# Graph attention loop on one core: two message tiles, sums in two halves, the transposed one-hot made by the activation engine

## What was changed

The sums of a step are cut in two: the first four columns are summed at the head of TensorE's step, the other four at its end, after both turns. Messages are made one step earlier, in two tiles in turn, and psS has two banks. The turn of the scan comes ahead of the turn of sta and takes the scan that VectorE makes in the same step from the sta turned the step before. `hot_t` moves from VectorE (one comparison) to ScalarE (a square of the distance, then the positive part of one less that square). The ring has seven slots instead of six.

```diff
-R = 6
+R = 7
-BASE = 5
+BASE = 6
...
+        apart = sb("apart", [P, GE])
+        here = sb("here", [P, z.NCH * P])
-        msg = sb("msg", [P, G, MROW])
+        msg = sb("msg", [P, 2, G, MROW])
-        psW = c.enter_context(nc.psum_tensor("ga_psW", [P, 2, 512], F32))
+        psW = c.enter_context(nc.psum_tensor("ga_psW", [P, 512], F32))
-        psS = c.enter_context(nc.psum_tensor("ga_psS", [P, 512], F32))
+        psS = c.enter_context(nc.psum_tensor("ga_psS", [P, 2, 512], F32))
...
+                v.tensor_scalar(here[:], k.pair_node[:], k.place[:, 0:1], -1.0, ALU.add, ALU.mult)
...
             @block.scalar
...
                     act.activation(sta[:], ring[:, ds(slot(group), G), HC1:HROW], ACT.Identity, bias=k.least[:, 1:2]
                                    ).then_inc(staged, 1)
+                    if not early or t + 3 >= 0:
+
+                        act.wait_ge(spread, now)
+                        act.nop()
+                        act.activation(apart[:], psB[:], ACT.Square, bias=here[:, ds(t + 3, 1)])
+                        act.drain()
+                        act.activation(hot_t[:, (u + 3) % 2, :], apart[:], ACT.Relu, bias=k.ones[:, 0:1], scale=-1.0
+                                       ).then_inc(spent, 1)
...
             @block.tensor
...
+                def sum_up(t, u, part):
+                    for j in part:
+                        o = pe.matmul(psS[:, u % 2, 0:MROW], hot[:, u, j, :], msg[:, u % 2, j, :],
+                                      start=j == 0, stop=j == G - 1)
+                    return o
...
+                    if n0:
+
+                        pe.wait_ge(messages, now)
+                        sum_up(t, u, range(0, G // 2))
                     if n3:
 
                         pe.wait_ge(spent, now)
...
-                    if n3 and not n2:
+                    if n3:
+
                         pe.wait_ge(marked, now)
+                        for j in range(G):
+                            pe.matmul(psX_v[:, j, :], hot[:, (u + 3) % U, j, :], ends[:, j, :], start=True, stop=True)
+                    if n4:
+
+                        pe.wait_ge(scanned, now)
+                        pe.sem_inc(pe_go, 1)
+                        pe.transpose(psI[:, 2 * P:2 * P + GH], scan[:], k.ident[0:GH, 0:GH])
 
                     pe.wait_ge(staged, now)
                     pe.sem_inc(pe_go, 1)
                     pe.transpose(psI[0:GH, 0:P], sta[:].rearrange("p j h -> p (j h)"), k.ident[:]).then_inc(turned, 1)
-                    if n3:
-
-                        pe.wait_ge(marked, now)
-                        for j in range(G):
-                            pe.matmul(psX_v[:, j, :], hot[:, (u + 3) % U, j, :], ends[:, j, :], start=True, stop=True)
-
-                    pe.wait_ge(scanned, now)
-                    pe.sem_inc(pe_go, 1)
-                    pe.transpose(psI[:, 2 * P:2 * P + GH], scan[:], k.ident[0:GH, 0:GH]).then_inc(back, 1)
-                    if not early or t >= 0:
-
-                        pe.wait_ge(messages, now)
-                        for j in range(G):
-                            o = pe.matmul(psS[:, 0:MROW], hot[:, u, j, :], msg[:, j, :], start=j == 0, stop=j == G - 1)
-                        o.then_inc(summed, 1)
+                    if n0:
+                        sum_up(t, u, range(G // 2, G)).then_inc(summed, 1)
...
             @block.vector
...
+                    v.wait_ge(turned, now)
                     if n3:
-
-                        v.wait_ge(back, now)
                         v.tensor_tensor(ends[:], psQ_v, k.last[:, ds(group(3) * G, G)].unsqueeze(2).to_broadcast(
                             [P, G, HEADS]), ALU.mult)
...
-                    if n0:
-                        if before:
-                            add_up(t - 1, block_no(-1))
-                        g = group(0)
-                        v.tensor_tensor(msg[:, :, HC1:], psN[:, 0:REL].unsqueeze(1).to_broadcast([P, G, REL]),
+                    v.tensor_tensor_scan(scan[:], flags[:, ds((group(4) % (2 * G)) * P, P)], psI[0:GH, 0:P], -BIG,
+                                         ALU.add, ALU.max).then_inc(scanned, 1)
+                    if before:
+                        add_up(t - 1, u + 1, block_no(-1))
+                    if n1:
+                        g = group(1)
+                        v.tensor_tensor(msg[:, s1, :, HC1:], psN[:, 0:REL].unsqueeze(1).to_broadcast([P, G, REL]),
                                         k.etf[:, ds(g * G, G)].unsqueeze(2).to_broadcast([P, G, REL]), ALU.is_equal)
 
                         v.wait_ge(weights, now)
...
-                    v.wait_ge(turned, now)
-                    v.tensor_tensor_scan(scan[:], flags[:, ds((group(4) % (2 * G)) * P, P)], psI[0:GH, 0:P], -BIG,
-                                         ALU.add, ALU.max).then_inc(scanned, 1)
-                    if n3:
-                        v.wait_ge(spread, now)
-                        v.tensor_scalar(hot_t[:, (u + 3) % 2, :], psB[:], k.pair_node[:, ds(t + 3, 1)], k.place[:, 0:1],
-                                        ALU.subtract, ALU.is_equal).then_inc(spent, 1)
```

More of the change, by code:

```diff
@@ L960, in attend @@
         psX = c.enter_context(nc.psum_tensor("ga_psX", [P, 512], F32))
-        psS = c.enter_context(nc.psum_tensor("ga_psS", [P, 512], F32))
+        psS = c.enter_context(nc.psum_tensor("ga_psS", [P, 2, 512], F32))
         gathered = [sem(f"gathered{s}") for s in range(R)]
         flagged = [sem(f"flagged{s}") for s in range(2)]
-        ready, room, go, pe_go, staged, turned, scanned, back, spread, spent, marked, maxed = (sem("m_" + x) for x in (
-            "ready", "room", "go", "pe_go", "staged", "turned", "scanned", "back", "spread", "spent", "marked", "maxed"))
+        ready, room, go, pe_go, staged, turned, scanned, spread, spent, marked = (sem("m_" + x) for x in (
+            "ready", "room", "go", "pe_go", "staged", "turned", "scanned", "spread", "spent", "marked"))
         shifts, args, weights, messages, summed = (
@@ L970, in attend @@
         psL_v = psX[:, 2 * P:2 * P + G * A2].rearrange("p (j a) -> p j a", j=G)
-        w = psW[:, :, 0:(G + 1) * HEADS].rearrange("p u (j h) -> p u j h", j=G + 1)
+        w = psW[:, 0:2 * (G + 1) * HEADS].rearrange("p (u j h) -> p u j h", u=2, j=G + 1)
         iota = psN[:, 0:P].unsqueeze(1).to_broadcast([P, G, P])
@@ L988, in _ @@
             def _(act):
-                act.sem_inc(weights, BASE - 1)
+                act.sem_inc(weights, BASE - 2)
+                act.sem_inc(spent, BASE - 3)
                 def step(t, u, group):
@@ L1014, in _ @@
             def _(pe):
-                pe.sem_inc(back, BASE - 4)
+                pe.sem_inc(turned, BASE - 5)
                 pe.sem_inc(summed, BASE)
                 pe.sem_inc(spread, BASE - 4)
+                def sum_up(t, u, part):
[3 more added lines that the diff above has]
+                    return o
                 def step(t, u, group, block_no):
@@ L1021, in step @@
                     now = t + BASE if early else pe.snap(t + BASE)
-                    n2, n3 = (not early or t + q >= 0 for q in (2, 3))
+                    n0, n2, n3, n4 = (not early or t + q >= 0 for q in (0, 2, 3, 4))
+                    if n0:
+                        pe.wait_ge(messages, now)
+                        sum_up(t, u, range(0, G // 2))
                     if n3:
@@ L1033, in step @@
                                       k.a12[:, ds(block_no(2) * A2, A2)], start=True, stop=True)
-                    if n3 and not n2:
-                        pe.wait_ge(marked, now)
-                    pe.wait_ge(staged, now)
-                    pe.sem_inc(pe_go, 1)
-                    pe.transpose(psI[0:GH, 0:P], sta[:].rearrange("p j h -> p (j h)"), k.ident[:]).then_inc(turned, 1)
                     if n3:
@@ L1045, in step @@
                             pe.matmul(psX_v[:, j, :], hot[:, (u + 3) % U, j, :], ends[:, j, :], start=True, stop=True)
-                    pe.wait_ge(scanned, now)
-                    pe.sem_inc(pe_go, 1)
-                    pe.transpose(psI[:, 2 * P:2 * P + GH], scan[:], k.ident[0:GH, 0:GH]).then_inc(back, 1)
-                    if not early or t >= 0:
-                        pe.wait_ge(messages, now)
-                        for j in range(G):
-                            o = pe.matmul(psS[:, 0:MROW], hot[:, u, j, :], msg[:, j, :], start=j == 0, stop=j == G - 1)
-                        o.then_inc(summed, 1)
-                for t in range(-4, U):
+                    if n4:
+                        pe.wait_ge(scanned, now)
+                        pe.sem_inc(pe_go, 1)
+                        pe.transpose(psI[:, 2 * P:2 * P + GH], scan[:], k.ident[0:GH, 0:GH])
+                    pe.wait_ge(staged, now)
+                    pe.sem_inc(pe_go, 1)
+                    pe.transpose(psI[0:GH, 0:P], sta[:].rearrange("p j h -> p (j h)"), k.ident[:]).then_inc(turned, 1)
+                    if n0:
```

(23 more changed lines are left out.)

## The computation

```python
h = (x @ W).reshape(n, HEADS, OUT_C)            # 8 heads of 32
a1 = jnp.sum(h * attn_l, axis=-1)
a2 = jnp.sum(h * attn_r, axis=-1)
e = leaky_relu(a1[src] + a2[dst], 0.2)
seg_max = segment_max(e, dst)
ex = jnp.exp(e - seg_max[dst])
denom = segment_sum(ex, dst)
out = segment_sum(h[src] * (ex / denom[dst])[:, :, None], dst)
```

## Where the time went without the edit

| | |
|---|---|
| time, median of 3 runs | 8314.66 us (8313.86 to 8317.8) |
| profiled execution: its time, its span | 8320.46 us, 8318.7 us |
| TensorE matmul busy, whole span | 6649.0 us (80%) |
| VectorE busy | 4163.2 us (50%) |
| ScalarE busy | 1094.1 us (13%) |
| GpSimd busy | 3454.7 us (42%) |
| the attention's sums, first and last start | 904.6 us, 3651.5 us |
| mean granted TensorE clock, 1200 to 3200 us | 0.81 |
| TensorE, VectorE, ScalarE, GpSimd busy in 2200 to 2700 us | 462.51, 340.82, 26.78, 279.95 us |

### Its profile

One profiled execution on the slowest core, in us unless ns is written; L12 is line 12 of the kernel. 1 busy time (PEld: TensorE's weight loads), 2 busy tenths in 40 slices (PEclk: granted clock), 3 DMA queues, 4 the chain that ended last, 5 costly groups with the idle time before them and its releaser, 6 DMA issues. The chain is left out here.

```text
span 8318.7 us, 112232 instructions
## 1 busy us (share of the span) xinstructions
PE 6649.0 (80%) x30827; PEld 5064.5 (61%) x30828; DVE 4163.2 (50%) x8329; ACT 1094.1 (13%) x2687; POOL 3454.7 (42%) x3656
## 2 busy tenths in 40 slices
PE   1676799999999999965981999977888888888494
PEld 1555677777777777754650444445766776667363
DVE  3311566666666666663236111136655555555443
ACT  0244000000000000012430222220000000000131
POOL 0000555555555555514031000005777777777233
PEclk9977688888888888866995999998888888888597
DMA  5000333323333332332231222212333333333244
GB/s 164 30 2 31 85 82 84 86 81 82 87 82 83 85 85 81 83 103 81 77 92 40 110 102 106 106 63 79 105 105 105 105 105 105 105 105 104 71 133 125
DMA packets 323308, 737.78 MB, mean 89 GB/s; under 512 B 86054, under 2 KB 188232, under 8 KB 309896
## 3 DMA queue, kind: packets, MB, share of 16 engines
q0 software_dynamic: 174720, 490.64, 21.0%
q1 hardware_dynamic: 148488, 246.18, 8.3%
HBM read 555.75 MB, written 195.47 MB: 90 GB/s over the span
## 5 line engine op out<-in xcount | busy, mean ns | idle before, releaser
L824 POOL DMA_INDIRECT ga_ring<-h_dram,src_at x1624 | 1535.2, 945 | 2029.8 <-issue 1302.1
L824 POOL DMA_INDIRECT rg_ring<-y_dram,src_at x1624 | 1535.2, 945 | 1762.9 <-ACTq L1202 1268.5
L1054 PE MATMUL ga_psS<-ga_msg,ga_hot 128*128 128x280 f32 x4032 | 1493.0, 545 | 0.0
L1221 PE MATMUL rg_psS<-rg_ring,rg_hot_w 128*128 x4032 | 1163.8, 453 | 328.8 <-SPq L803 220.4
L1221 PEld LDWEIGHTS rg_psS<-rg_ring,rg_hot_w 128*128 128x128 f32 x4032 | 917.8, 232 | 585.2 <-issue 416.9
L1054 PEld LDWEIGHTS ga_psS<-ga_msg,ga_hot 128*128 128x128 f32 x4032 | 1053.0, 267 | 351.4
L1125 DVE SCALAR_TENSOR_TENSOR ga_hot<-ga_psN,pair_node,dstf 128x1024 f32<-128x1024 f32 x255 | 327.4, 1284 | 835.6 <-PE ga_psS L1054 833.2
L1411 PE MATMUL rr_psY<-rr_wr,rr_xt 128*128 128x512 f32 x1568 | 686.0, 596 | 0.0
L1137 DVE SCALAR_TENSOR_TENSOR ga_msg<-ga_psW,ga_ring 128x2112 f32<-128x2112 f32 x252 | 591.7, 2348 | 0.3 <-issue 0.3
L1032 PEld LDWEIGHTS ga_psX<-a,ga_hot_t 128*128 128x128 f32 x4064 | 501.3, 193 | 55.2 <-issue 19.0
L1411 PEld LDWEIGHTS rr_psY<-rr_wr,rr_xt 128*128 128x128 f32 x1568 | 294.5, 190 | 367.2 <-issue 367.2
(11 more groups left out here) (305 smaller groups left out, 7823.1 us busy)
## 6 DMA issues: line engine op xcount, KB each, us to landing
y_dram<-rr_y SPq DMA_DIRECT2D x98, 1024.0 KB, 3.9
f_x<-xg_dram SPq DMA_DIRECT2D x224, 128.0 KB, 2.1
yg_dram<-f_y SPq DMA_DIRECT2D x224, 128.0 KB, 1.7
ga_ring<-h_dram,src_at POOLq DMA_INDIRECT x1624, 2.8
rg_ring<-y_dram,src_at POOLq DMA_INDIRECT x1624, 2.7
xg_dram<-x SPq DMA_DIRECT2D x2, 6272.0 KB, 33.2
f_w<-L_ffn_W SPq DMA_DIRECT2D x16, 512.0 KB, 8.9
h_dram<-at_row SPq DMA_DIRECT2D x49, 136.0 KB, 1.8
```

The costliest lines, as they stand in the source:

```text
L824: p.indirect_dma_start(ring[:, (g % R) * G + j, :], None, table, bass.IndirectOffsetOnAxis(ap=rows[:, g * G + j:g * G + j + 1], axis=0)).t ...
L1054: o = pe.matmul(psS[:, 0:MROW], hot[:, u, j, :], msg[:, j, :], start=j == 0, stop=j == G - 1)
L1221: o = pe.matmul(psS[:, u % 2, 0:C], hot_w[:, u % 2, j, :], rows[:, j, :], start=j == 0, stop=j == G - 1)
```

## Measured

The kernel now needs 4.4% less time.

The kernel after takes 7951.91 us (median of 4 runs, 7943.62 to 7952.4) against 8315.24 us of the kernel before on the same chip (8313.86 to 8317.8). The ratio is 0.956, with a 95% interval of 0.9544 to 0.9577: 363 us faster. The profiled execution spans 7950.3 us.

What follows compares the result with a forecast made beforehand. The prediction took TensorE to bound the attention loop: 8315 - 204 (wait) - 430 (clock) + 40 (gathers) = 7720 us, with a range of 7640 to 8000 us; with the clock unchanged, near 8110 us.

Steps and rivals of the forecast that it cites:

- The wait: In the attention loop, TensorE's 0.81 us wait for VectorE's scan goes away in 252 steps, saving 204 us.
- The clock: In the loop's sums, the granted clock stays at 1.00 without an idle spell, saving 1.7 us a step, 430 us.
- The gathers: GpSimd's gathers, 2003 us against TensorE's 2046 us in the loop, starve TensorE now and then, costing 40 us or so.
- ScalarE's longer step: In the loop, it holds back sta's turn until TensorE idles more: 11 us a step, some 8400 us; slower had chance 0.05.

## Afterwards

### Why the prediction was right in its direction and short in its size

The main cause of the measured 363 us is that TensorE, which bounds the attention loop, no longer waits for VectorE's scan in each step. The wait was 0.81 us and is 0.00; over 252 steps that is 204 us. The other cause, 0.69 us a step or 174 us by the same count, is that its clock falls less often and for shorter: half clock took 744 of 2000 us before and 543 us after. The two come to 378 us, 16 us more than the loop gained.

The forecast was 7720 us, in a range of 7640 to 8000 us, and the kernel took 7951.9 us. That this lies inside the range is in part luck: the range had room for a clock that comes back only in part, but the prediction named no mechanism for that. It had the clock either near 1.00 or where it was.

**The wait, forecast at 204 us: right.** The prediction held that turning a scan made a step earlier, with half of the sums in between, leaves TensorE nothing to wait for. It was busy 1850 of 2000 us in the loop before and 2000 of 2000 after.

**The clock, forecast at 430 us: this is the step that failed.** The prediction held that the clock falls because TensorE idles ahead of the sums, and would stay at 1.00 once the idle spell was gone. It took what came just before the fall for its cause. After the change TensorE never idles, and the clock in the loop is still 0.86; 1.27 us a step, about 320 us, are still lost to it. That term measured 174 us instead of 430 us. The 430 us came from a single step, in which 1.7 us were lost; the mean of the loop was 1.96 us, since some falls lasted twice as long, and that step's 10.65 us were less than the mean of 10.87 us. So there was even more to gain than the prediction held.

**What takes the clock down is the stretch of narrow matmuls ahead of the sums.** These are the matmuls of psL (the targets' values, read through `hot_t`) and of psX (the maxima), which load 128 columns of weights for 16 or 8 columns of data: 32 instructions in 3.6 us of a step. They count as busy in the profile and ran at a granted clock of 1.00, 2.4 GHz; it fell to 0.50, 1.2 GHz, shortly after them. In the kernel after, 137 of 159 falls began within the first 1.1 us of the sums and 22 in the two turns just ahead. Three runs show the cause:

- With these matmuls widened to 128 columns, and nothing else, in the kernel after, the granted clock was 1.00 and the kernel took 7670.2 us.
- With the same widening in the kernel before, 0.64 us of idle still ahead of the sums in every step, the clock was 1.00 too and the kernel took 7848.5 us. So an idle spell of this length alone does not bring the fall.
- With half of the sums set between the two groups of narrow matmuls and no width added, the clock was 0.98 and the kernel took 7777.7 us. So the same narrow matmuls hardly bring the fall where dense ones stand between them.

The turns of scan and sta, which also stand ahead of the sums, stay in all three runs, so they do not bring it by themselves.

The idle spell seems to have made that stretch worse. Before, there were 184 falls in 184 steps: 103 began in the sums and 81 in the idle spell itself, among them all 35 that lasted twice as long as the others. After, there were 159 falls in 213.5 steps, all short. That the missing idle spell is what spared these falls agrees with the runs, but none took the spell away alone, so it is not shown.

The Trainium skill's page "TensorE: Matmul & The Clock Gate", in its Part 1 on the HAM clock gate, says that a monitor of how busy TensorE has been passes either half or all of a 2.4 GHz clock. The two levels agree: every clock record here is 0.50 or 1.00. In its section "HAM oscillation — how this bites in real kernels" the page puts such falls down to spells in which TensorE idles. This case differs, and the measurement decides: the kernel after loses its clock with TensorE busy 2000 of 2000 us.

**The gathers, 40 us forecast for a starved TensorE: not reached.** The prediction had the gathers come into play at 8.1 us a step, 2046 us for the loop against 2003 us of gathers; by its own sum the loop would have been 2747 - 204 - 430 = 2113 us, farther from them. At 9.37 us a step GpSimd still waited for room in the ring 301.3 us in 2000. With the narrow matmuls widened, at 8.22 us a step, that wait was down to 53.5 us in 1800, but TensorE showed no wait for the gathers there either.

**That ScalarE's longer step might hold TensorE back: it did not.** Its two passes take 2.26 us in steps of 9.37 us. Nor did they help: with the comparison put back on VectorE the kernel took 7949.4 us, the time of the kernel after. VectorE had time to spare for it: it then still waited 163.6 us in 1800 for TensorE's turn of sta.

Four parts were not tried one by one: two message tiles, the sums in halves, the scan turned a step later, the seventh slot of the ring. Together they take the wait away; which of them suffice stays open.

### What to carry to other kernels

A TensorE that is busy all the time need not run at full clock. Look at the granted clock within a step, and where it falls, look back past the last idle spell at what the matmuls before it were made of: a run of matmuls with few data columns can be the cause, and they can be spread between dense ones, or widened where that costs little (here 1.85 to 1.93 us became 1.95 us for 16 instructions). Taking the comparison off VectorE bought nothing here, where TensorE no longer waited for VectorE; the rest of the change did it.

### What was not expected of the hardware

Matmuls that do more made the kernel faster: 128 columns in place of 16 and 8 cost up to 0.10 us per 16 instructions and gave back 1.27 us a step in the sums. And the cost shows up in other instructions than those that cause it: the narrow matmuls themselves ran at a clock of 1.00, the sums behind them, in the step shown, at 0.70.
